# The product of the softmax sums issued behind the sixth of seven score tiles instead of the fourth

### What does this kernel compute?

```python
q = ln @ Wq + bq
kv = concat([xn, ln], axis=1) @ Wkv + bkv
k, v = split(kv, 2, axis=-1)                # 8 batches, 8 heads, 822 keys, 100 queries
sim = einsum('bhid,bhjd->bhij', q, k) * DH ** -0.5
attn = softmax(sim, axis=-1)
out = einsum('bhij,bhjd->bhid', attn, v) @ Wo + bo
```

### What was edited?

In units 2 to 15 `spread_sums(u - 1)` is issued behind score tile c = 5 instead of c = 3, so 24 of TensorE's matmuls later. The instructions of every engine are the same ones, and the order on VectorE, ScalarE and GpSimd stays as it was. Units 0 and 1 are untouched.

```diff
                     elif u == 1 and c == 2:
                         spread_maxima(0)
-                    elif u > 1 and c == 3:
+                    elif u > 1 and c == 5:
                         spread_sums(u - 1)
```

### Where does the old version spend its time?

How to read it: one execution, slowest core, us unless ns; L and a number is a source line. 1 busy time by engine, 2 the same in 40 slices (tenths; PEclk the granted TensorE clock), 3 DMA queues, 4 the chain that set the end, 5 groups by cost and what they waited for, 6 DMA issues and landing times.

```text
span 1036.4 us, 14901 instructions
## 1 busy us (share of the span) xinstructions
PE 997.6 (96%) x5274; PEld 918.5 (89%) x5275; DVE 820.6 (79%) x1083; ACT 585.4 (56%) x766; POOL 167.4 (16%) x169
## 2 busy tenths in 40 slices
PE   8999999989999999999999999999989999999995
PEld 6979999889999999999999999998867888888884
DVE  7888456898989989898899977885768947928981
ACT  4527565545546565464554646672646847838861
POOL 3625000111111011100111000000111211221220
PEclk9999999989999999999999999999998999999998
DMA  9433888562653817447283313978358956938960
GB/s 277 126 117 125 300 259 286 123 124 77 177 93 97 180 55 190 79 129 150 56 192 77 88 40 97 314 265 296 119 155 307 358 186 222 356 126 282 362 228 8
DMA packets 107117, 183.88 MB, mean 177 GB/s; under 512 B 27936, under 2 KB 48928, under 8 KB 107058
## 3 DMA queue, kind: packets, MB, share of 16 engines
q1 hardware_dynamic: 102834, 172.64, 54.7%
q0 software_dynamic: 4224, 10.46, 4.4%
HBM read 146.94 MB, written 37.11 MB: 178 GB/s over the span
## 4 chain that ended last, share of the span: by engine, by line
PE 75%; DVE 9%; DMA 8%; issue 3%; ACT 2%; SPq 1%; POOL 0%; DVEq 0%; POOLq 0%; ACTq 0%
PE bank L585 21%; PE bank L586 21%; PE bank L587 21%; DMA qf<-scr_q 5%; PE bank L1337 2%; DVE str__65 L1719 1%; PE bank L1061 1%; PE bank L1063 1%; PE bank L1062 1%; PE bank L1156 1%; DMA xin<-in_x 1%; DMA zr<-scr_z 1%; PE bank L1187 1%; PE bank L1186 1%; PE bank L1141 1%
## 5 line engine op out<-in xcount | busy, mean ns | idle before, releaser
L1735 DVE TENSOR_TENSOR wsl<-stage,wsh 128x2048 fp32r<-128x2048 f32 x63 | 143.6, 2290 | 22.9 <-ACT wsh L1525 18.9
L585 PE MATMUL bank<-ph,xn_h 128*128 128x400 f32 x384 | 140.4, 366 | 0.0
L585 PE MATMUL bank<-qt_h,xt_h 128*128 128x400 f32 x384 | 134.2, 349 | 0.0
L586 PE MATMUL bank<-pl,xn_h 128*128 128x400 f32 x384 | 133.6, 348 | 0.0
L586 PE MATMUL bank<-qt_l,xt_h 128*128 128x400 f32 x384 | 132.9, 346 | 0.0
L587 PE MATMUL bank<-ph,xn_l 128*128 128x400 f32 x384 | 132.8, 346 | 0.0
L587 PE MATMUL bank<-qt_h,xt_l 128*128 128x400 f32 x384 | 132.4, 345 | 0.0
L1525 ACT CAST wsh<-stage 128x2048 fp32r<-128x2048 f32 x63 | 120.4, 1918 | 14.3 <-PE bank L587 7.5
L1475 ACT ACTIVATE pa<-bank,rsr 128x400 f32<-128x400 f32 x96 | 56.4, 591 | 75.7 <-PE bank L587 75.6
L1498 ACT ACTIVATE zf<-zf,gbm 128x400 f32<-128x400 f32 x64 | 39.6, 627 | 103.7 <-DVE zf L2001 103.7
L585 PEld LDWEIGHTS bank<-ph,xn_h 128*128 128x128 f32 x384 | 73.3, 191 | 2.5 <-DVE zf L2001 0.4
(11 more groups left out here) (278 smaller groups left out, 2364.1 us busy)
## 6 DMA issues: line engine op xcount, KB each, us to landing
stage<-in_W SPq DMA_DIRECT2D x63, 1024.0 KB, 6.5
scr_q<-st SPq DMA_DIRECT2D x16, 800.0 KB, 6.5
qf<-scr_q SPq DMA_DIRECT2D x16, 800.0 KB, 7.5
scr_z<-zf SPq DMA_DIRECT2D x16, 800.0 KB, 4.5
zr<-scr_z SPq DMA_DIRECT2D x16, 800.0 KB, 6.3
rt<-in_ctxT SPq DMA_DIRECT2D x7, 1444.0 KB, 22.0
raw<-in_ctx SPq DMA_DIRECT2D x8, 768.0 KB, 6.0
raw<-in_ctx SPq DMA_DIRECT2D x8, 512.0 KB
```

Of the source, the lines that this page charges most:

```text
L585: pe.matmul(dest, lh, rh, start=start and k == 0, stop=False)
L586: pe.matmul(dest, lh, rl, start=False, stop=False)
L1735: return dve.tensor_tensor(dst, src, high.bitcast(F32), ALU.subtract)
```

### How fast was the old version?

| What | Value |
|---|---|
| the three timed runs | 1037.42, 1037.92, 1032.33 us |
| the profiled execution's own time, and its span | 1038.23 us, 1036.4 us |
| TensorE matmul, weight load | 997.6 us (96%), 918.5 us (89%) |
| VectorE, ScalarE, GpSimd | 820.6 us (79%), 585.4 us (56%), 167.4 us (16%) |
| chain that ended last | PE 75%, DVE 9%, DMA 8% |
| eight small products of `spread_sums` in unit 9 (L1162) | begin at 449.26 us, the next score product at 449.91 us |
| waits for VectorE at the helpers, 210 to 700 us (PE) | L1156 5.4 us in 3, L1149 4.9 us in 2, L1162 1.6 us in 1 |
| PE busy in 402.20 to 431.60 us, and in 431.60 to 461.00 us | 28.00 us, 29.40 us of 29.40 us |

### What was expected?

TensorE was taken to bound the attention, VectorE close behind. Odd units 10 us, even units 13 less about 6, last unit about 2, less 1.6 of vanished waits: about 17 us more, so 1054 us, range 1043 to 1063.

### What happened to the run time?

The kernel now needs 1.7% more time.

The changed kernel takes 1055.56 us (median of ten runs, 1052.67 to 1059.48) against 1037.67 us for the kernel before (ten runs, 1032.33 to 1043.48): a ratio of 1.0169, 95% interval 1.0143 to 1.0196, some 18 us slower. The profiled execution took 1053.22 us with a span of 1051.5 us.

The account below looks back on a forecast made before the run.

Parts of the forecast that it names:

- What costs the time: VectorE's reciprocal runs later, and everything queued in order behind it that TensorE's two maxima products wait for; about 17 us more.
- The even units: Seven even units: TensorE stalls about 1.8 us each before the maxima end, 13 us, less about 6 us of existing stalls.
- The odd units: Six odd units (3 to 13): TensorE stalls about 1.65 us each at the maxima products, 10 us in all.
- The last unit: turn_maxima stands in the middle of the last unit's context product; about 2 us more.
- The wait for the sums that disappears: TensorE's waits at the sums' product vanish, 1.6 us less.
- The way through GpSimd and DRAM stays hidden: The reciprocals' way through GpSimd starts 1 to 3 us later but stays hidden behind the late VectorE.
- The other side: If VectorE mostly reaches the reciprocal as late as in unit 8, the later product costs it nothing: 1035 us.
- The sum: All terms over odd, even and last units, less the vanished waits: about 17 us more.

### Why was the prediction right?

The forecast was 1054 us (1043 to 1063), slower; 1055.56 us were measured, 1.69% slower.

- **What costs the time.** The prediction said that TensorE will wait for what VectorE has queued behind the reciprocal of the sums: product behind the sixth tile, so reciprocal late, so row work, maxima and shifts late. That is the main cause, shown in two ways. In the changed kernel's trace VectorE waits at the reciprocal 14 times, 25.6 us in all, never so before, and TensorE's pauses between 210 and 735 us grow from 9.9 to 23.5 us, while its own work took as long (997.4 against 997.6 us busy). And with the reciprocals' way through DRAM left out as a wait from both kernels, the later product still cost 15.1 us (1053.93 against 1038.85 us; 16.1 us without the longest of the ten baseline runs), with nearly the same pauses. The Trainium skill's page "Trainium Architecture — The Big Picture", section "Inside one NeuronCore", says that engines run their own instruction streams and synchronize only through semaphores; the trace agrees: no instruction was added, one product only came 24 matmuls later, and VectorE began to wait for TensorE at the reciprocal and TensorE then for VectorE.
- **The even units.** Forecast was a stall of 1.8 us at the transposes of the maxima; measured were 1.66 us in each of the seven. The sum was the right one: 0.8 us for sums and reciprocal and 6.7 us to the end of the maxima against TensorE's 0.65 + 5.1 us. The stalls that the even units of the kernel before already had were put at 6 us and were 6.7 us, of which 4.9 us at the transposes.
- **The odd units.** Forecast was 1.65 us at the two maxima products; measured were 1.44 us, but at another place. This step missed the earliest wait: the first context product of an odd unit waits for the last part of the row work, which stands behind the reciprocal as well, and TensorE comes to it 1.45 us after tile 6 begins, before it comes to any maxima product. The stall there gives VectorE the time for the rest, so none follows at the maxima. That 1.65 lies so near 1.44 is luck. In unit 9 of the changed kernel VectorE needed 10.05 us from the reciprocal to the end of the shifts operand (461.44 to 471.49), against 10.76 us before, and TensorE without the early pause would have come to it near 470.5 us (an estimate from the distances of the kernel before), so the stall as forecast would have been about 1.0 us. With the product late in the odd units alone, the kernel had the seven pauses of 1.44 us, 1.0 us at the transposes, and took 1.11% more; late in the even units alone 0.97% more (their traces show 4.5 and 6.7 us more of pauses, not all of the 12 and 10 us). With half of the row work moved in front of the reciprocal, the pause vanished from units 3 to 11, though the kernel took 2.16% more than the kernel before, for other waits.
- **The last unit.** Forecast 2 us at the transposes in the middle of the context product; measured 1.44 us at its beginning and 0.29 us at the transposes.
- **The wait for the sums that disappears.** Forecast 1.6 us; TensorE's wait at that product is gone from the trace after.
- **The way through GpSimd and DRAM stays hidden.** It did in the changed kernel (VectorE waits 1.7 us for it, before and after). But it was near: in the odd units from 3 to 13 GpSimd had the reciprocals in place 2.3 to 3.2 us ahead of the first eviction in the kernel before and 0.8 us ahead in the changed one, less than the stall of 1.44 us that delays that eviction. With the reciprocal behind all row work and the product at its old place, the kernel took 2.3% more, and VectorE waited 27.6 us in 10 for exactly this way. The prediction did not see how near it was.
- **The other side**, that VectorE comes to the reciprocal too late for the product to matter: it came late in unit 8 (0.33 us of waiting), and even there the pause grew from 1.40 to 1.66 us. Of the other 13 times it waited 0.44 us once and 1.97 to 2.40 us twelve times, so the condition did not hold.
- **The sum.** Forecast 17 us; 13.6 us in TensorE's pauses of the traces, 15.1 us between the spans, 17.9 us between the medians. So the terms of the forecast added up to nearly 4 us more than the pauses that they stand for, and the time came within 2 us partly by luck, as the difference of the medians holds more than the pauses: 1.3 us of the spans' difference arose ahead of unit 2, where nothing was changed, and the profiled execution of the changed kernel (1053.22 us) was 2.3 us below its median. The product one tile earlier (behind the fifth) cost nothing (ratio 0.9981, 0.9935 to 1.0028): the loss is no share per tile but what is left when the slack of about one tile (2.2 us) is used up.

### What carries over to other kernels?

A small instruction that another engine waits for in order moves everything queued behind that wait: before shifting it, list what stands behind the wait on the other engine, and for each entry find the earliest instruction that needs it, not only the one in view (here the row work, needed 1.45 us after tile 6 begins, ahead of the maxima). Then compare the delay with the slack, which is a threshold: here one tile of delay was free, two cost 1.7%. And before mending such a stall by reordering, look for the limits next to it: here two repairs removed the pause of the odd units and gained nothing, as the reciprocals' way and, by the traces, the queries' load stood close behind.

### What did the runs show of the hardware that was not expected?

A pause can cost more than its own length, for the granted clock can fall after it, and the length alone does not tell whether it will. The windows below show PE busy, PEld busy, DVE, ACT, POOL, then the granted clock, DMA share and GB/s. In the changed kernel a pause of 1.66 us (499.26 to 500.92) leaves the clock at 1.00, the level of 2.4 GHz, and so do the other thirteen pauses of 1.43 to 1.67 us in its units 2 to 15:

```profile
498.00:502.00 4.00, 2.33 (x15) 2.00 (x14) 3.79 (x6) 0.82 (x1) 1.15 (x2) 1.00 0.25 55
502.00:506.00 4.00, 4.00 (x22) 3.71 (x21) 3.46 (x8) 0.79 (x2) 3.85 (x4) 1.00 0.19 69
```

In the kernel before, though, the one pause of 1.65 us (ending at 226.73, at the sums of unit 2) is followed by 0.57, most of it at half clock, 1.2 GHz:

```profile
224.00:228.00 4.00, 2.35 (x17) 2.01 (x17) 3.79 (x6) 2.54 (x4) 0.00 (x0) 1.00 0.19 6
228.00:232.00 4.00, 4.00 (x15) 3.97 (x14) 4.00 (x7) 0.59 (x1) 0.58 (x1) 0.57 0.72 66
```

Its pause of 3.52 us (490.69 to 494.21) is followed by 0.58:

```profile
490.00:494.00 4.00, 0.69 (x4) 0.34 (x2) 3.93 (x7) 1.52 (x1) 0.58 (x1) 1.00 0.36 105
494.00:498.00 4.00, 3.79 (x14) 3.76 (x15) 3.75 (x7) 0.00 (x0) 1.82 (x4) 0.58 0.25 43
```

In the kernel with the product behind the sixth tile and all row work in front of the reciprocal, one of 5.16 us (from 664.0) is followed by 0.50 and 0.71:

```profile
664.00:668.00 4.00, 0.00 (x0) 0.00 (x0) 0.00 (x0) 0.00 (x0) 0.49 (x1) 0.94 0.99 304
668.00:672.00 4.00, 2.89 (x9) 2.89 (x10) 3.52 (x4) 2.12 (x3) 0.39 (x1) 0.50 1.05 397
672.00:676.00 4.00, 4.00 (x18) 4.00 (x17) 2.15 (x5) 3.99 (x6) 0.00 (x0) 0.71 0.13 47
```

That kernel has only 18.0 us of pauses against 23.5 us in the changed one, but its TensorE is busy 1004.6 us against 997.4 us for the same matmuls, and its span is as long (1052.1 against 1051.5 us). Taking what is missing from 1.00 in each 4 us from 200 to 740 us gives, as an estimate, 11.9 us of lost clock there, 3.4 us in the changed kernel and 6.8 us in the kernel before. So the changed kernel had more pauses and lost less clock by them. The Trainium skill's page "TensorE: Matmul & The Clock Gate", section "What's actually happening", says the clock has just these two levels, full when busy and half after idleness; the traces agree in that 0.50 and 1.00 are the lowest and the highest value seen, and by that rule the values between them are means over stretches that hold both.
